# Up-projection's second K block as 64x64 quarters, turning ahead of the down-projection, and attention's sums turned by VectorE

## The chip, the cores and the metric

One NeuronCore of a Trainium2 chip runs the whole program in one launch. The metric is the device time of one execution in microseconds. TensorE (PE) multiplies matrices into PSUM, VectorE (DVE), ScalarE (ACT) and GpSimd (POOL) work beside it, SyncE (SP) mostly issues DMAs. Each runs its own instructions in order and waits for the others through semaphores.

## What is computed

Two transformer-like layers on `x` of 4 x 16 x 16 positions with 192 channels (1024 tokens), all in float32. Cut to what matters:

```python
x = x + conv_moe(ln_c(x))     # stage A: 8 experts 192->512->192, 2 of 8 per token, and a shared expert
t = t + ffn_moe(ln_t(t))      # stage B: 8 experts 192->768->192, 1 of 8 per token
x = x + attention(ln_c(x))    # 12 heads of 16, 4 images of 256 tokens, relative positions
t = t + ffn_moe2(ln_t(t))     # stage D: 8 experts 192->768->192, 2 of 8 per token

h = gelu(x @ w1[e] + b1[e]);  y = h @ w2[e] + b2[e]        # one expert
probs = softmax(q @ k.T * scale + rel_h + rel_w);  out = (probs @ v) @ proj_w + proj_b
```

## The kernel before

The stages follow one another. **A mixture-of-experts stage** (A, B, D) norms the tokens, finds each token's experts, gives every token a slot, and works in tiles of 128 slots: 20 tiles in A, 12 in B, 20 in D. A tile is two halves of 64 slots, each of one expert. GpSimd's `tiles` gathers a tile's 128 rows from DRAM by an indirect DMA (`fetch`, L544), four tiles ahead at most, and scatters the results (`store`, L556); both are on its one queue, in the order fetch(j + 4), store(j).

TensorE's `experts` does for each tile: `tile_xt` (L833 to L836) turns the gathered rows, so that channels lie on partitions: channels 0 to 127 as block 0, channels 128 to 191 and a row of ones (for the bias, made by `ones_col`) as block 1. `up` (L857) multiplies by the first layer: for each 128 hidden channels, half of the tile, K block c (128 rows, then 65 rows) and group g of 64 output rows one matmul of 64 columns. The two g go to the two column halves of the array and PSUM partitions. A float32 matmul shows as two passes in the trace. `down` (L872 for the first half's expert, L874 for the second's) multiplies by the second layer. The order in `step(j)` is up(j+1) first half, down(j) first half, turning of tile j+2, up(j+1) second half, down(j) second half. ScalarE's `gelu_tile` (L661) takes each half of the up-projection from PSUM at once, and `take_out` (L672) copies the second half's second-layer weights for the next tile. VectorE copies the tile's first-layer weights of both experts (`take_layer`, L1339: 128 rows and 65 rows of each), the turned channels (`take_channels`, L1344), and adds the second bias (L1365).

**Attention** works in 12 steps of 4 heads. In iteration k TensorE does `scores(k+1, p)` (L1059, two heads on two row halves of the array) and `scores_across(k, p)` (L1082) for p = 0, 1, then `over_back(k-3)` (L1113), `values(k-1)` (L1097, four heads on four column tiles of 32), `sums_across(k-2)` (L1106) and `maxima_across(k+1)` (L1069). VectorE finds the maxima of scores (L1477) and subtracts them from q through `less_max` (L1483), which needs `maxima_across`. The softmax' sums come as a 17th row of each head's values. Before, ScalarE copies the values and sums to SBUF (`outputs`, L746), TensorE turns them (`sums_across`), VectorE takes reciprocals (L1488), GpSimd spreads them over 32 columns (L625), TensorE turns them back (`over_back`), and VectorE multiplies (`normalise`, L1494). `project(b)` (L1120) after every third step applies the output projection of an image, and `add` (L1499) adds it to x. After the last step come stage D's front: norm, turning and gate products.

`keep_warm` (L774) multiplies by the identity to fill waits. The order of everything is written out by hand in the code; nothing reorders it.

## Time and profile before

| what | value |
|---|---|
| runs | 513.07 us median of 3 (512.41 to 513.16) |
| profiled execution | 512.57 us, of it 511.0 from first to last instruction |
| mean granted TensorE clock | 0.993 |
| busy: TensorE, VectorE, ScalarE, GpSimd | 95%, 57%, 33%, 36% of the span |
| chain that ended last | TensorE 82%, VectorE 8%, DMA 6% |
| its largest lines | L857 25%, L872 16% |
| stages (experts' part of A, B, D; attention) | 57 to 132, 166 to 231, 389 to 496; about 270 to 367 us |

A busy share of TensorE says little by itself, as neighbouring passes overlap; the distance between the starts of like blocks says what one costs. So the rows below give starts.

### The profile page before, as it was taken

The page shows a single profiled execution, that of the slowest core. Times are in us where ns is not written, and L with a number is a line of the kernel's source. Part 1 is how long each engine was busy: PE and PEld are TensorE (multiplying, and loading weights), DVE is VectorE, ACT ScalarE, POOL GpSimd, SP SyncE. Part 2 cuts the span into 40 slices and gives each one's busy share as a digit, 9 for nine tenths or more (in the row PEclk, how much of TensorE's full clock was granted, in tenths as well). Part 3 has the DMA queues.
Part 4 walks back from the last instruction along what each step waited for, and adds up shares of the span by engine and source line. Part 5 has one row for each costly group of instructions (what it writes and reads, how often), then busy time and mean ns, then how long its engine had stood idle before and what let it go on. Part 6 is the DMA issues. An engine that isn't in the chain of part 4 may idle for free.

```text
span 511.0 us, 18558 instructions
## 1 busy us (share of the span) xinstructions
PE 483.7 (95%) x7664; PEld 415.7 (81%) x7664; DVE 290.5 (57%) x758; ACT 169.4 (33%) x288; POOL 186.5 (36%) x306
## 2 busy tenths in 40 slices
PE   6999999999998999999999999997979999999995
PEld 5547899999987999999477667664869999999994
DVE  5463467676467656535434656653476556565644
ACT  2313143434020334335530443333103343434420
POOL 4523167675223455422700000111115355555420
PEclk9999999999999999999999999998998999999999
DMA  8999921212393111103154799910101111111116
GB/s 246 252 265 259 306 80 49 64 51 58 108 342 119 35 42 42 42 19 113 44 173 114 202 259 251 238 54 1 63 31 34 35 41 38 47 36 44 32 33 185
DMA packets 48005, 56.82 MB, mean 111 GB/s; under 512 B 5292, under 2 KB 39726, under 8 KB 47921
## 3 DMA queue, kind: packets, MB, share of 16 engines
q1 hardware_dynamic: 41700, 44.54, 32.3%
q0 software_dynamic: 4992, 10.23, 7.3%
q8 instruction: 62, 1.02, 0.9%
q10 hardware_dynamic: 1232, 0.89, 0.7%
q14 instruction: 19, 0.16, 0.1%
HBM read 42.66 MB, written 12.98 MB: 109 GB/s over the span
## 4 chain that ended last, share of the span: by engine, by line
PE 82%; DVE 8%; DMA 6%; issue 2%; SPq 1%; ACT 1%; POOL 0%; ACTq 0%; DVEq 0%; POOLq 0%
PE bank L857 25%; PE bank L872 16%; PE bank L1059 4%; PE bank L1082 4%; PE bank L774 3%; PE bank L916 3%; PE bank L918 3%; PE bank L1097 3%; PE bank L989 2%; PE bank L833 2%; PE bank L836 2%; PE bank L952 2%; DMA gather<-y_rows 2%; PE bank L1120 2%; DMA x<-in_x 1%
## 5 line engine op out<-in xcount | busy, mean ns | idle before, releaser
L857 PE MATMUL bank<-xt,arena 128*64 128x64 f32 (+1 forms) x3712 | 122.4, 221 | 1.1 <-DVE xt L1344 1.1
L857 PEld LDWEIGHTS bank<-xt,arena 128*64 128x64 f32 (+1 forms) x3712 | 120.8, 137 | 3.1 <-DVE xt L1344 1.5
L556 POOL DMA_INDIRECT y_rows<-gather,store_row x52 | 58.4, 1123 | 85.1 <-DVE gather L1365 80.4
L661 ACT ACTIVATE hidt<-bank 128x384 f32<-128x384 f32 (+1 forms) x104 | 46.7, 449 | 128.8 <-PE bank L857 124.7
L544 POOL DMA_INDIRECT gather<-x_rows,fetch_row x52 | 55.7, 1071 | 46.8 <-POOL fetch_row L541 31.1
L874 PE MATMUL bank<-arena,hidt 128*64 128x192 f32 x384 | 72.4, 327 | 0.0
L872 PE MATMUL bank<-w,hidt 128*64 x384 | 72.4, 326 | 0.0
L1339 DVE COPY arena<-w 128x768 f32 (+1 forms) x128 | 63.7, 557 | 13.8 <-issue 9.6
L774 PE MATMUL bank<-ident 128*128 128x128 f32 x528 | 67.2, 287 | 4.0 <-POOL token_at L514 4.0
L774 PEld LDWEIGHTS bank<-ident 128*128 128x128 f32 x528 | 63.9, 200 | 4.8 <-POOL token_at L514 4.0
L1365 DVE TENSOR_TENSOR gather<-bank,w_bias 64x192 f32<-64x192 f32 x64 | 22.7, 355 | 58.9 <-PE bank L874 58.5
L872 PEld LDWEIGHTS bank<-w,hidt 128*64 128x64 f32 x384 | 47.8, 137 | 5.1
L672 ACT ACTIVATE arena<-w 128x1152 f32 x32 | 37.2, 1164 | 36.3 <-DVE expert_of L1310 20.1
L874 PEld LDWEIGHTS bank<-arena,hidt 128*64 128x64 f32 x384 | 47.8, 137 | 0.0
L738 ACT ACTIVATE arena<-bank 128x512 f32<-128x512 f32 x48 | 26.0, 595 | 44.5 <-PE bank L1082 44.5
L1477 DVE TENSOR_REDUCE arena<-bank 128x2 f32<-128x512 f32 x48 | 30.9, 687 | 13.2 <-PE bank L1059 13.2
L874 PE MATMUL bank<-xn,hidt 128*64 128x192 f32 x160 | 32.3, 326 | 0.0
L872 PE MATMUL bank<-arena,hidt 128*64 x160 | 32.3, 326 | 0.0
L625 POOL COPY arena<-arena 128x256 f32<-128x256 f32 x12 | 4.9, 406 | 74.3 <-DVE arena L1488 74.3
L1059 PE MATMUL bank<-arena 48*128 48x256 f32 x192 | 27.2, 403 | 2.0 <-DVE arena L1477 2.0
L1082 PE MATMUL bank<-arena 49*128 49x256 f32 x192 | 25.0, 378 | 1.6 <-DVE arena L1483 0.8
L1344 DVE COPY xt<-bank 128x256 f32<-128x256 f32 x52 | 22.0, 424 | 7.3 <-PE bank L836 6.7
(187 smaller groups left out, 792.5 us busy)
## 6 DMA issues: line engine op xcount, KB each, us to landing
w<-in_w_b SPq DMA_DIRECT2D x8, 576.0 KB
w<-in_w_d SPq DMA_DIRECT2D x8, 576.0 KB
x_rows<-xn SPq DMA_DIRECT2D x20, 192.0 KB, 3.4
arena<-in_fc SPq DMA_DIRECT2D x8, 384.0 KB
w<-in_w_b SPq DMA_DIRECT2D x8, 384.0 KB
w<-in_w_d SPq DMA_DIRECT2D x8, 384.0 KB
xn<-y_rows SPq DMA_DIRECT2D x12, 192.0 KB, 3.4
q_rows<-w SPq DMA_DIRECT2D x3, 768.0 KB, 4.3
```

What stands on the lines that cost most here:

```text
L544: pool.indirect_dma_start(out=xs[u], out_offset=None, in_=x_rows, in_offset=bass.IndirectOffsetOnAxis(fetch_row[u][:, :], 0)).then_inc(til ...
L556: pool.indirect_dma_start(out=y_rows, out_offset=bass.IndirectOffsetOnAxis(store_row[u][:, :], 0), in_=y[u], in_offset=None).then_inc(stor ...
L661: act.activation(hidt[u][:, n * per:(n + 1) * per, :], h_ps[u][n][:, 0:per * P].rearrange("p (k t) -> p k t", t=P), ACT.Gelu).then_inc(s.h ...
L672: act.activation(s.tile_out[j % 2], s.w_out[:, ds(e, 1), :, :].rearrange("p o k c -> p (o k) c"), ACT.Copy).then_inc(tile_out_in, 1)
L774: pe.matmul(scratch[:, 0:P], ident[:, :], ident[:, :], start=True, stop=True)
L857: last = pe.matmul(h_ps[u][n][g * SEG:(g + 1) * SEG, k * P + half * SEG:k * P + (half + 1) * SEG], s.tile_w[u][half][0:rows, c, f:f + SEG] ...
L872: pe.matmul(y_banks[u][0:SEG, 0:C], hidt[u][:, k, 0:SEG], s.w_out[:, ds(e, 1), k, :], start=(k == 0), stop=(k == s.chunks - 1))
L874: last = pe.matmul(y_banks[u][SEG:P, 0:C], hidt[u][:, k, SEG:P], s.tile_out[u][:, k, :], start=(k == 0), stop=(k == s.chunks - 1))
L1059: last = pe.matmul(s_banks[(first + h) % 3][:, n * HW:(n + 1) * HW], q_ring[s % RING][rows, p, n * P:(n + 1) * P], k_ring[s % RING][rows, ...
L1082: last = pe.matmul(t_banks[(first + h) % 3][:, k * HW:(k + 1) * HW], k_ring[s % RING][rows, p, k * P:(k + 1) * P], q_less[s % 2][rows, p, ...
L1339: dve.tensor_copy(s.tile_w[u][half][0:rows, c, :], s.w_in[0:rows, c, ds(e, 1), :].rearrange("p o f -> p (o f)"))
L1477: dve.tensor_reduce(neg_max[s % 2][:, i // 2, :, 64 * (i % 2) + 3 * HD], s_banks[h % 3].rearrange("p (n k) -> p n k", n=QT), AX.X, ALU.max ...
```

## The change

**Experts.** The first-layer weights' rows 128 to 191 are kept in two halves of hidden channels, one on partitions 0 to 63 and one on 64 to 127 (`load_rest`: two DMAs of half the columns for one), and `tile_xt` turns channels 128 to 191 twice, to both partition halves, where before one was the row of ones. `up` now does the whole of block 0 first (the same matmuls), and then block 1 in matmuls of 64 rows by 64 columns: n chooses the row half, g the column half, so that four neighbouring matmuls lie on four quarters of the array and write two banks. It signals once, at its end. The bias goes into the Gelu: `gelu_tile` is 8 (A) or 12 (B, D) instructions of 64 columns with a bias from `tile_bias`, which VectorE fills (`take_bias`) after y. `step(j)` is up(j+1) whole, turning of tile j+2, down(j) whole. `take_layer` copies 128 rows of the whole and 128 rows of half the columns.

**Attention.** `outputs`, `sums_across`, GpSimd's spreading and `over_back` are gone. VectorE turns the values with their sums in 32x32 blocks out of PSUM (`turn_sums`), takes the reciprocals (`over_sums`), turns them back, spread over 32 columns (`widen`), and multiplies straight from PSUM (`normalise`). These stand between the maxima of a step. `values(k-1)` waits for `normalise(k-2)`, since both use the one bank of values. The projection of image b moves to iteration 3b + 4 with its addition, and stage D's first norms one iteration ahead; one projection is left after the loop.

```diff
+            def load_rest(s, up, e):
+                for n in range(2):
+                    sp.dma_start(s.w_in[1][n * REST:(n + 1) * REST, e, :],
+                                 a[up][e][P:C, n * s.width // 2:(n + 1) * s.width // 2]).then_inc(s.weights, 16)
...
             def gelu_tile(s, j, u):
+                per = s.chunks // 2
+                act.wait_ge(s.h_ps, j + 1)
+                act.wait_ge(s.first_bias, j + 1)
                 for n in range(2):
-                    act.wait_ge(s.h_ps, 2 * j + n + 1)
-                    per = s.chunks // 2
-                    act.activation(hidt[u][:, n * per:(n + 1) * per, :],
-                                   h_ps[u][n][:, 0:per * P].rearrange("p (k t) -> p k t", t=P), ACT.Gelu).then_inc(s.hidt, 1)
+                    for k in range(per):
+                        for half in range(2):
+                            own = slice(half * SEG, (half + 1) * SEG)
+                            last = act.activation(hidt[u][:, n * per + k, own], h_ps[u][n][:, k * P + half * SEG:k * P + (half + 1) * SEG],
+                                                  ACT.Gelu, bias=tile_bias[u][:, half, n * per + k:n * per + k + 1])
+                    last.then_inc(s.hidt, 1)
...
-                pe.matmul(dst[SEG:P, 1, :], ones_col[:, :], ident[:, :], start=True, stop=True)
+                pe.matmul(dst[SEG:P, 1, :], src[:, P:C], ident[:, :], start=True, stop=True)
...
+            def up(s, j, u):
+                pe.wait_ge(s.tile_xt, j + 1)
+                if j >= 2:
+                    pe.wait_ge(s.hidt, 2 * j - 2)
                 per = s.chunks // 2
+                for n in range(2):
+                    for k in range(per):
+                        for half in range(2):
+                            for g in range(2):
+                                f, own = (n * per + k) * P + g * SEG, slice(half * SEG, (half + 1) * SEG)
+                                pe.matmul(h_ps[u][n][g * SEG:(g + 1) * SEG, k * P + half * SEG:k * P + (half + 1) * SEG],
+                                          s.tile_w[u][half][0][:, f:f + SEG], xt[u][:, 0, own],
+                                          start=(k == 0 and half == 0), stop=False, skip_group_check=True)
                 for k in range(per):
                     for half in range(2):
-                        own = slice(half * SEG, (half + 1) * SEG)
-                        for c, rows in ((0, P), (1, REST + 1)):
-                            for g in range(2):
-                                f = (n * per + k) * P + g * SEG
+                        for g in range(2):
+                            for n in range(2):
+                                rows, f, own = slice(n * REST, (n + 1) * REST), k * P + g * SEG, slice(half * SEG, (half + 1) * SEG)
                                 last = pe.matmul(h_ps[u][n][g * SEG:(g + 1) * SEG, k * P + half * SEG:k * P + (half + 1) * SEG],
-                                                 s.tile_w[u][half][0:rows, c, f:f + SEG], xt[u][0:rows, c, own],
-                                                 start=(c == 0), stop=(c == 1))
+                                                 s.tile_w[u][half][1][rows, f:f + SEG], xt[u][rows, 1, own],
+                                                 start=False, stop=(k == per - 1 and half == 1), skip_group_check=True)
                 last.then_inc(s.h_ps, 1)
...
                 def step(j, u, first, left):
+                    if left >= 1:
+                        up(s, j + 1, 1 - u)
+                    if left >= 2:
+                        tile_xt(s, j + 2, u, False)
                     for n in range(2):
-                        if left >= 1:
-                            up(s, j + 1, 1 - u, n, first)
                         down(s, j, u, n)
-                        if n == 0 and left >= 2:
-                            tile_xt(s, j + 2, u, False)
...
             def values(s):
                 pe.wait_ge(c_exp, HEADS_A_STEP * (s + 1))
                 pe.wait_ge(c_v_pad, s // 3 + 1)
-                if s >= 1:
-                    pe.wait_ge(c_o, s)
-                if s >= 2:
-                    pe.wait_ge(c_over, s - 1)
+                if 1 <= s < STEPS - 1:
+                    pe.wait_ge(c_norm, s)
...
+            def take_bias(s, j, u):
+                for half in range(2):
+                    e = dve.snap(tile_expert[u][half], min_val=0, max_val=E - 1)
+                    last = dve.tensor_copy(tile_bias[u][:, half, 0:s.chunks], s.w_in_bias[:, ds(e, 1), :].rearrange("p o k -> p (o k)"))
+                last.then_inc(s.first_bias, 1)
...
+            def turn_sums(s):
+                dve.wait_ge(c_o_ps, s + 1)
+                dve.transpose(sums_turned[s % 2], values_at(s)).then_inc(c_turned, 1)
+
             def over_sums(s):
-                dve.wait_ge(c_sum_ps, s + 1)
-                dve.wait_ge(c_o, min(s + 2, STEPS))
-                dve.reciprocal(over_sum[s % 2], sums_at(s).rearrange("p (n j r) -> p n j r", n=QT, r=32)[:, :, :, HD]).then_inc(c_over, 1)
+                dve.wait_ge(c_turned, s + 1)
+                dve.reciprocal(over_sum[s % 2], sums_turned[s % 2].rearrange("p (b r) -> p b r", r=32)[:, :, HD]).then_inc(c_over, 1)
+
+            def widen(s):
+                dve.wait_ge(c_over, s + 1)
+                dve.transpose(over_wide[s % 2].rearrange("p (b r) -> p b r", r=32),
+                              over_sum[s % 2].rearrange("p (b o) -> p b o", o=1).broadcast_to([P, HW // 32, 32])).then_inc(c_wide, 1)
 
             def normalise(s):
-                dve.wait_ge(c_over_ps, s + 1)
+                dve.wait_ge(c_wide, s + 1)
...
-                dve.tensor_tensor(o_all[:, s % 3, :], o_sums[:, s % 3, :], over_bank(s)[:, 0:HW], ALU.mult).then_inc(c_norm, 1)
+                dve.tensor_tensor(o_all[:, s % 3, :], values_at(s), over_wide[s % 2], ALU.mult).then_inc(c_norm, 1)
```

Where instructions stand, at the places that matter (names: `xt`, `gather`, `hidt` and `bank` are the turned channels, gathered rows, hidden values and PSUM; `arena` and `w` hold weights, or attention's buffers).

TensorE in the middle of stage D, from the end of a tile's second down-projection on, before:

```order
L872 ISA
L872 MATMUL bank<-w,hidt 64x192
L874 MATMUL bank<-arena,hidt 64x192
L833 MATMUL bank<-ident,gather 64x128
L834 MATMUL bank<-ident,gather 64x128
L835 MATMUL bank<-ident,ones_col 64x128
L836 MATMUL bank<-ident,gather 64x128
L857 MATMUL bank<-xt,arena 64x64 x24
```

The same place after, from the whole up-projection on:

```order
L853 MATMUL bank<-xt,arena 64x64 x24
L861 MATMUL bank<-xt,arena 64x64 x24
L831 MATMUL bank<-ident,gather 64x128
L832 MATMUL bank<-ident,gather 64x128
L833 MATMUL bank<-ident,gather 64x128
L834 MATMUL bank<-ident,gather 64x128
L876 ISA
L876 MATMUL bank<-w,hidt 64x192
L878 MATMUL bank<-arena,hidt 64x192
```

The two runs of 24 matmuls that a down-projection separated (one half of the hidden channels each, both K blocks mixed) now follow each other, L853 for block 0 and L861 for block 1, with the turning behind them.

VectorE in one step of attention without a projection, before, from one subtraction of the maxima to the next:

```order
L1483 TENSOR_TENSOR arena<-arena,bank 128x512
L1488 RECIPROCAL arena<-bank 128x8
L1477 TENSOR_REDUCE arena<-bank 128x2 x4
L1494 TENSOR_TENSOR arena<-arena,bank 128x256
L1483 TENSOR_TENSOR arena<-arena,bank 128x512
```

And after:

```order
L1465 TENSOR_TENSOR arena<-arena,bank 128x512
L1469 STREAM_TRANSPOSE arena<-bank 128x256
L1459 TENSOR_REDUCE arena<-bank 128x2
L1473 RECIPROCAL arena<-arena 128x8
L1459 TENSOR_REDUCE arena<-bank 128x2
L1477 STREAM_TRANSPOSE arena<-arena 128x256
L1459 TENSOR_REDUCE arena<-bank 128x2
L1484 TENSOR_TENSOR arena<-bank,arena 128x256
L1459 TENSOR_REDUCE arena<-bank 128x2
L1465 TENSOR_TENSOR arena<-arena,bank 128x512
```

The transposes stand after the subtraction and after the second maximum; the product, which stood behind all four maxima, now stands behind the third.

TensorE after the last step's `scores_across`, before:

```order
L1113 MATMUL bank<-ident,arena 128x128 x2
L1097 MATMUL bank<-arena 32x256 x8
L1106 MATMUL bank<-ident,arena 128x128 x2
L1113 MATMUL bank<-ident,arena 128x128 x2
L1097 MATMUL bank<-arena 32x256 x8
L1106 MATMUL bank<-ident,arena 128x128 x2
L1120 MATMUL bank<-arena 128x192 x6
L766 MATMUL bank<-ident,xn 96x128 x4
```

And after:

```order
L1098 MATMUL bank<-arena 32x256 x16
L764 MATMUL bank<-ident,xn 96x128 x4
L783 MATMUL bank<-gated,gate_xt 128x8
L784 MATMUL bank<-gated,gate_xt 128x8
L764 MATMUL bank<-ident,xn 96x128 x2
L783 MATMUL bank<-gated,gate_xt 128x8
L784 MATMUL bank<-gated,gate_xt 128x8
L1107 MATMUL bank<-arena 128x192 x6
```

Both last blocks of values follow each other, and of the two projections after the loop one is left.

## Rows read from the trace of the kernel before

**Rows 1.** Stretches: length, busy us (instructions) of five engines, clock, DMA share, GB/s.

```profile
57.00:130.00 73.00, 72.11 (x1748) 67.89 (x1746) 49.65 (x133) 31.03 (x59) 45.78 (x69) 1.00 0.30 85
349.00:358.00 9.00, 6.41 (x50) 3.24 (x54) 2.70 (x11) 2.56 (x5) 1.52 (x3) 0.81 0.00 1
390.00:492.00 102.00, 101.47 (x2532) 96.89 (x2530) 58.68 (x132) 41.55 (x59) 50.95 (x72) 1.00 0.14 38
```

**Rows 2.** Timeline of TensorE, a tile of stage D: start us, us, engine, line.

```profile
474.70 1.57 PE L857 MATMUL bank<-xt,arena 128*64 128x64 f32 x48
...
476.09 0.33 PE L872 MATMUL bank<-w,hidt 128*64 x1
...
479.88 1.57 PE L857 MATMUL bank<-xt,arena 128*64 128x64 f32 x48
```

**Rows 3.** Timeline of GpSimd, gathers in stage A; idle before in brackets.

```profile
87.56 1.32 POOL L544 DMA_INDIRECT gather<-x_rows,fetch_row  x1 [0.76 <-DVE gather L1365]
...
98.59 1.13 POOL L544 DMA_INDIRECT gather<-x_rows,fetch_row  x1 [0.76 <-DVE gather L1365]
```

**Rows 4.** Timeline of VectorE, one attention step.

```profile
306.76 0.69 DVE L1483 TENSOR_TENSOR arena<-arena,bank 128x512 f32<-128x512 f32 x1 [1.39 <-PE bank L1069]
...
307.82 1.29 DVE L1477 TENSOR_REDUCE arena<-bank 128x2 f32<-128x512 f32 x2 [0.25 <-PE bank L1059]
...
309.73 1.29 DVE L1477 TENSOR_REDUCE arena<-bank 128x2 f32<-128x512 f32 x2 [0.62 <-PE bank L1059]
...
310.97 0.42 DVE L1494 TENSOR_TENSOR arena<-arena,bank 128x256 f32<-128x256 f32 x1
...
312.78 0.69 DVE L1483 TENSOR_TENSOR arena<-arena,bank 128x512 f32<-128x512 f32 x1 [1.38 <-PE bank L1069]
```

**Rows 5.** Timeline of TensorE, the same step.

```profile
308.56 1.14 PE L1059 MATMUL bank<-arena 48*128 48x256 f32 x8
...
310.49 0.44 PE L1113 MATMUL bank<-ident,arena 128*128 128x128 f32 x2
...
310.86 1.07 PE L1097 MATMUL bank<-arena 128*32 128x256 f32 x16
...
311.86 0.44 PE L1106 MATMUL bank<-ident,arena 128*128 128x128 f32 x2
...
312.14 0.60 PE L1069 MATMUL bank<-ident,arena 128*128 128x128 f32 x4
```

**Rows 6.** Timeline of TensorE from 310.860 to 310.884: what starts or runs in it.

```profile
310.86 0.42 PE L1097 MATMUL bank<-arena 128*32 128x256 f32 x4
```

**Rows 7.** Timeline of TensorE around the first turning of stage D.

```profile
389.40 0.28 PE L774 MATMUL bank<-ident 128*128 128x128 f32 x1
...
389.61 0.32 PE L833 MATMUL bank<-ident,gather 128*64 128x128 f32 x1
...
389.77 0.27 PE L833 MATMUL bank<-ident,gather 128*64 128x128 f32 x1
...
389.88 0.27 PE L836 MATMUL bank<-ident,gather 128*64 128x128 f32 x1
```

**Rows 8.** Groups by line and shape: count | busy us, mean ns | idle before.

```profile
L672 ACT ACTIVATE arena<-w 128x1152 f32 x32 | 37.2, 1164 | 36.3 <-DVE expert_of L1310 20.1 <-PE bank L874 16.2
```

**Rows 9.** Timeline of ScalarE: twelve copies with a pointer operand, and 64 columns alone.

```profile
229.44 6.33 ACT L704 ACTIVATE w<-arena,own_pair 96x256 f32<-96x256 f32 x12 [2.52 <-PE bank L874]
...
375.61 0.26 ACT L648 ACTIVATE eshifted<-shifted 128x64 f32<-128x64 f32 x1 [4.36 <-DVE shifted L1254]
```

**Rows 10.** Timeline of VectorE and TensorE, attention's third subtraction, last one, and end.

```profile
289.08 0.69 DVE L1483 TENSOR_TENSOR arena<-arena,bank 128x512 f32<-128x512 f32 x1 [1.17 <-PE bank L1069]
...
348.75 0.69 DVE L1483 TENSOR_TENSOR arena<-arena,bank 128x512 f32<-128x512 f32 x1 [1.39 <-PE bank L1069]
...
364.58 2.19 PE L1120 MATMUL bank<-arena 128*128 128x192 f32 x12
...
366.80 0.56 DVE L1499 TENSOR_TENSOR x<-x,bank 128x384 f32<-128x384 f32 x1 [1.36 <-PE bank L1120]
```

More of the change, by code:

```diff
@@ L125, in build @@
         xt = [sb(f"xt{u}", [P, 2, P]) for u in range(2)]
+        gate_xt = [sb(f"gate_xt{u}", [CH + 1, 2, P]) for u in range(2)]
+        tile_bias = [sb(f"tile_bias{u}", [P, 2, FB // P]) for u in range(2)]
+        fc1_bias, w1_bias = sb("fc1_bias", [P, E, FA // P]), sb("w1_bias", [P, E, FB // P])
         y = [gather2[:, DEPTH + u, :] for u in range(DEPTH)]
@@ L152, in carve, with carve_first @@
             return ap.rearrange(f"p ({' '.join(names)}) -> p {' '.join(names)}", **dict(zip(names, dims)))
-        tile_w_a = [[carve(tile_words, P, 2, FA) for _ in range(2)]]
+        def carve_first(words, f):
+            return carve(words, P, f), carve(words, P, f // 2)
+        tile_w_a = [[carve_first(tile_words, FA) for _ in range(2)]]
         hidt = [carve(hidt_words, P, FB // P, P) for _ in range(2)]
@@ L233, in build, with __init__ @@
         class Stage(Norm):
-            def __init__(self, name, eps, choices, tiles, width, w_in, w_out, bias, tile_w, tile_out, gate_w, gate_rows):
+            def __init__(self, name, eps, choices, tiles, width, w_in, w_in_bias, w_out, bias, tile_w, tile_out, gate_w, gate_rows):
                 super().__init__(name, eps)
@@ L1100, in values @@
                 last.then_inc(c_o_ps, 1)
-            def sums_across(s):
-                pe.wait_ge(c_o, s + 1)
-                for n in range(QT):
-                    last = pe.transpose(sums_at(s)[:, n * P:(n + 1) * P], o_sums[:, s % 3, n * P:(n + 1) * P], ident[:, :])
-                last.then_inc(c_sum_ps, 1)
-            def over_back(s):
-                pe.wait_ge(c_wide, s + 1)
-                for n in range(QT):
-                    last = pe.transpose(over_bank(s)[:, n * P:(n + 1) * P], over_wide[s % 2][:, n, :], ident[:, :])
-                last.then_inc(c_over_ps, 1)
             def project(b):
@@ L1334, in take_layer @@
                 if not first:
-                    dve.wait_ge(s.h_ps, 2 * j - 2)
+                    dve.wait_ge(s.h_ps, j - 1)
                 for half in range(2):
                     e = dve.snap(tile_expert[u][half], min_val=0, max_val=E - 1)
-                    for c, rows in ((0, P), (1, REST + 1)):
-                        dve.tensor_copy(s.tile_w[u][half][0:rows, c, :],
-                                        s.w_in[0:rows, c, ds(e, 1), :].rearrange("p o f -> p (o f)"))
+                    for c in range(2):
+                        dve.tensor_copy(s.tile_w[u][half][c], s.w_in[c][:, ds(e, 1), :].rearrange("p o f -> p (o f)"))
+            def take_bias(s, j, u):
[3 more added lines that the diff above has]
+                last.then_inc(s.first_bias, 1)
             def take_channels(s, j, u):
@@ L1554, in with_bias, with by_channel @@
         return np.concatenate([w, bias[None]], 0)
+    def by_channel(bias):
+        return bias.reshape(E, -1, P).transpose(2, 0, 1)
     qkv = with_bias(g["L1_conv_qkv_w"], g["L1_conv_qkv_b"])
```

168 lines of the change are left out of this document (73 added, 95 removed).

## The prediction

> **What bounds the kernel now.** I read the stretches first, then the timeline of TensorE in one tile of a mixture-of-experts stage, then the same for attention. Of stage D's 102 us TensorE is busy 101.47 at a full granted clock (1.00, the 2.4 GHz level), VectorE 58.68 and ScalarE 41.55 [rows 1]: in B and D the time is TensorE's instruction stream and nothing else. One tile of D lasts from 474.70 to 479.88, 5.18 us; half an up-projection runs from 474.70 to 476.09 for 48 passes, which are 24 pairs at 58 ns, the two passes of a pair on the two column halves of the array [rows 2]. Stage A looks the same (72.11 of 73.00 us busy, 3.65 us for each of 20 tiles [rows 1]), but GpSimd beside it is no freer: from gather to gather it needs (98.59 - 87.56) / 3 = 3.68 us, and what it waits for in between lies in its own chain [rows 3]. So A has two limits of one size. An attention step lasts 6.02 us on VectorE, from one subtraction of the maxima (306.76) to the next (312.78) [rows 4], and TensorE's blocks fill it nearly [rows 5].
>
> **The up-projection.** Of 96 passes a tile in B and D, the first K block keeps 48 (24 pairs, 24 x 58 ns = 1.39 us). The second block's 48 become 12 groups of four quarters. Does a group take 58 ns? Four passes on four column tiles start together, all four within 0.02 us, and end 0.42 after the first start [rows 6]; eight passes of 256 columns on two row halves take 1.14 us [rows 5], where one after the other they would need twice the four passes' time. Columns and rows each run side by side here, and I take it that both together do. Then the block falls from 1.39 to 0.70 us: -0.70 in B and D, and with 16 fours of 24 (512 columns for 768) -0.46 in A.
>
> Against it stands a change of the array's layout, twice a tile: whole rows, then row halves, then whole rows again. The nearest rows are one change of layout, from full width to column halves: the pass at 389.40 is followed at 389.61 and that at 389.77, where passes of this size follow at 0.11 (389.77 to 389.88). The change costs 0.10 + 0.05 = 0.15 us [rows 7], so 0.30 a tile. Bounds are 0 (if only a change in columns counts) and 0.18 each; I take 0.15, as this is the same sort of switch. The Trainium skill, TensorEngine Tiling (Array Packing), Key Properties, says that changing the tiling mode, not just the tile, drains the engine; it speaks against this change, and by it the 0.15 is paid both times. The trace agrees with its 0.21 for 0.11.
>
> So a tile of B and D goes from 5.18 to 5.18 - 0.70 + 0.30 = 4.78. For 12 + 20 = 32 tiles this is -0.40 x 32 = **-12.8 us**, from -11 (0.18) to -14.7 (0.12).
>
> *What has to stay hidden there.* ScalarE had two Gelus a tile and now has 12 of 64 columns with a bias, and TensorE signals it once, after the whole up-projection; from there to its own down-projection lie a turning, the down-projection of the tile before (together 5.18 - 2 x 1.39 = 2.40) and a whole up-projection. Its load is 12 c + 1.16 for the second expert's copy [rows 8] + about 0.25 for the register load and waits. c has two ends: twelve instructions with a pointer operand took 6.33 us for 256 columns each, 0.51 apart, 0.13 in proportion to 64; one of 64 columns alone took 0.26 [rows 9]. I take 0.20, since back to back they overlap: 3.8 of 4.78, hidden; above c = 0.28 it isn't. By the Trainium skill, ScalarE: Activation LUTs, What ACT_TABLE_LOAD costs, a pointer operand adds some 93 ns and neighbours overlap by as much, an estimate of 0.24 for c and 4.3 us a tile, hidden too. VectorE is busy 58.68 / 20 = 2.9 us a tile in D [rows 1]; two of its four weight copies lose half their columns and it gains two small copies of the biases; even at 3.4, with nothing saved, it is under 4.78. The bias copies stand behind the sums of y, before the next tile's weights; that pushes the turned channels' copy back by some 0.3 us, and about 1 us is left to the up-projection that waits for it.
>
> *Stage A.* TensorE would need 3.65 - 0.46 + 0.30 = 3.49, and GpSimd's cycle is 3.68 [rows 3]. GpSimd's work is unchanged, so in the middle of the stage its cycle stays the step. VectorE copies a quarter less beside it, which may shorten stretched gathers (1.32 and 1.13 in the rows): between 0 and 0.19 a cycle; half of it, for 14 cycles, is -1.4. At both ends, some six tiles in all, no gather is waited for and TensorE's 0.16 counts: -1.0. A gives **-2.4**, from -1 to -3.7.
>
> *Free edits.* Eight DMAs more in each set of weights are issued by SyncE ahead of stage A's store of the rows, with the same bytes; the shared experts' products cover them at A's start, attention's steps before D: nothing, and if that cover were gone the issue of eight loads, a few us, once a stage. Turning ahead of the down-projection only changes places within the tile: nothing, unless a gather is late, and then the down-projection is held up too.
>
> **Attention.** Per step TensorE loses the transposes back (310.49 to 310.86, 0.37) and those of the sums (311.86 to 312.14, 0.28) [rows 5], 0.65 in all. VectorE gains two 32x32-block transposes of 128x256. They aren't in this trace; the nearest row is its 128x256 product from PSUM, 0.42 [rows 4]. The ends are half of it and 0.8; I take 0.42. Counted from the subtraction's start (0): the first maximum can't start before 1.06 (307.82), since it waits for scores, so the first transpose and, from 0.6, up to 0.5 us are free. The third maximum waits for scores until 2.97 (309.73), which hides the reciprocal and the second transpose up to about 0.65. The new price is the product: it stands behind the third maximum, 2.97 + 0.61 (two maxima take 1.29) + 0.42 = 4.00, and TensorE's next values now wait for it (they overwrite the one bank that it reads). Queued behind that wait are the maxima's transposes and so VectorE's next subtraction. Values start at 4.05 where TensorE is free at 3.73 (310.49); before, 4.10. After them 1.00 for the block and 0.64 + 0.05 to the subtraction: 5.75 for 6.02. Of 0.65 us removed 0.27 arrives.
>
> The whole stretch, from the subtraction at 289.08 to the last addition to x at 366.80, took 77.72 us [rows 10]. Now: nine steps x 5.75 = 51.75, three projections within them (2.19 by the row, some 2.05 to the next block's start) = 6.15, and the end. There the old chain went through TensorE, ScalarE, VectorE and GpSimd for each of three steps and held one projection more. Now both last value blocks follow at 3.74 after the last subtraction; at the 1.2 GHz level, which the granted clock of 0.81 over 349 to 358 shows for a part [rows 1], they take 2 x 1.93 and end at 7.8. Then transposes, reciprocals and products of both (four times 0.42 less overlap, and 0.3): 9.7; the projection: 11.9; the addition at 12.0, for 366.80 - 348.75 = 18.05 before [rows 10]. Sum 51.75 + 6.15 + 12.0 = 69.9: **-7.8**. With transposes at twice the price and a projection at the low clock -3.5; with the full clock at the end -10.
>
> **Sum.** -12.8 - 2.4 - 7.8 = -23.0. The profiled execution took 512.57 us, 1.57 of it around its span of 511.0 and unchanged; the median of the runs is 513.07, 0.1% above. 512.57 - 23.0 = **489.6 us**, 483 to 498 by the bounds above.
>
> **Rivals.**
> *Quarters go two at a time* (slower). In the up-projection now 48 passes start in 1.39 us, 29 ns each, and no row shows more of them for long; four at 7 ns were a burst, followed by a long pass. If 29 ns is the rate at which passes start, the second block stays at 1.39 and the switches are paid for nothing: +0.30 x 32 + 0.30 x 20 - 7.8 = +7.8, 520.4 us. It decides from about 110 ns a group, where the quarters' gain no longer pays for switches and attention. The Trainium skill, TensorE: Matmul & The Clock Gate, has start-to-start never below about 25 ns however small the pass; as a rule for the whole array that would be 100 ns a group, 511 us as an estimate; the four starts within 0.02 us speak against that reading. 8%.
> *No switch cost between whole and half rows*: 0.30 x 32 more, A held by GpSimd: 480.0. 8%.
> *Attention gives nothing* (the product still later, or slow transposes): 497.4. 6%.
> *ScalarE becomes the bound*: at c = 0.33 a tile of B and D takes 12 x 0.33 + 1.4 = 5.36, +5.8 in all, A some +2: 512.6, no change. Nothing in the rows reaches it for 64 columns. 4%.
> That the edits don't do what they say: GpSimd in A is that case, and is in the sum.
>
> **How the numbers follow.** The forecast has 74%. Faster by over 0.2% (about what a measurement of this kernel can tell from no change): 74 + 8 + 6 = 88%. Within: ScalarE's 4%. Slower: 8%. The range goes from 479.5, which takes in the case without switches, to 499, which takes in attention without gain; 12% of rivals and the tails of the forecast lie outside.
>
> **What would show it.** In D: the distance from one up-projection to the next, 4.78; its last 48 passes in 0.70; two gaps of 0.15 around them; no wait of TensorE for ScalarE. In A: TensorE idle before the turning, for a gather, about 0.1 to 0.2 a tile. In attention: 5.75 from subtraction to subtraction, TensorE waiting 0.3 us for the product before values, transposes near 0.42; 12 us from the last subtraction to the last addition. It is wrong if groups of four take over 80 ns, if Gelus follow at over 0.28, or if a transpose takes over 0.6.

## The result, and the profile after

The changed kernel took 494.23 us (median of 4 runs, 491.0 to 495.47) beside 512.74 of the kernel before: a ratio of 0.963, interval 0.958 to 0.968. Two repeats on other occasions gave 0.968 (0.965 to 0.972) and 0.969 (0.966 to 0.972). So it is faster by 15.6 to 18.5 us, inside the range, where 23 were forecast. The first profiled execution took 491.0 us (span 489.3, mean clock 1.00), the fastest of all of this kernel; the repeats' profiles took 495.8 and 497.7.

Busy time by stretch, in the columns of [rows 1], first profile: the middle of stage A, and stage D.

```profile
57.00:130.00 73.00, 71.67 (x1764) 61.70 (x1761) 53.81 (x175) 52.15 (x180) 42.74 (x70) 1.00 0.21 61
374.00:473.00 99.00, 97.91 (x2573) 89.69 (x2572) 58.98 (x178) 74.12 (x260) 49.59 (x76) 1.00 0.15 41
```

TensorE still fills D. ScalarE's share has nearly doubled (74.12 for 41.55 in [rows 1]) and stays beside it. TensorE's timeline of one tile of D, which answers to [rows 2]:

```profile
441.45 1.57 PE L853 MATMUL bank<-xt,arena 128*64 128x64 f32 x48
442.94 0.93 PE L861 MATMUL bank<-xt,arena 64*64 64x64 f32 x48
443.80 0.32 PE L831 MATMUL bank<-ident,gather 128*64 128x128 f32 x1
...
446.24 1.57 PE L853 MATMUL bank<-xt,arena 128*64 128x64 f32 x48
```

4.79 us from up-projection to up-projection, for 5.18. The first block takes 1.49 to the start of the second (1.39 of passes, 0.10 of change), the 48 quarter passes 0.86 with the change back. ScalarE's timeline beside it, where twelve Gelus take 2.56 us (0.21 each), with its idle time for TensorE in brackets:

```profile
443.94 2.56 ACT L669 ACTIVATE hidt<-bank,tile_bias 128x64 f32<-128x64 f32 x12 [1.02 <-PE bank L861]
```

VectorE in an attention step, to set beside [rows 4], and the wait of TensorE in it:

```profile
302.44 0.69 DVE L1465 TENSOR_TENSOR arena<-arena,bank 128x512 f32<-128x512 f32 x1 [1.03 <-PE bank L1072]
303.05 0.44 DVE L1469 STREAM_TRANSPOSE arena<-bank 128x256 f32<-128x256 f32 x1
...
304.78 0.43 DVE L1477 STREAM_TRANSPOSE arena<-arena 128x256 f32<-128x256 f32 x1
...
306.02 0.41 DVE L1484 TENSOR_TENSOR arena<-bank,arena 128x256 f32<-128x256 f32 x1
...
308.28 0.69 DVE L1465 TENSOR_TENSOR arena<-arena,bank 128x512 f32<-128x512 f32 x1 [1.24 <-PE bank L1072]
```

```profile
306.58 1.07 PE L1098 MATMUL bank<-arena 128*32 128x256 f32 x16 [0.33 <-DVE arena L1484]
```

5.84 us from subtraction to subtraction here (5.83 in most steps) for 6.02, the transposes at 0.44 and 0.43, and 0.33 of waiting for the product. The end of attention, from the last subtraction to the last addition, answers to the last rows of [rows 10]: 10.35 for 18.05 us.

```profile
341.56 0.69 DVE L1465 TENSOR_TENSOR arena<-arena,bank 128x512 f32<-128x512 f32 x1 [1.03 <-PE bank L1072]
...
351.91 0.56 DVE L1489 TENSOR_TENSOR x<-x,bank 128x384 f32<-128x384 f32 x1 [1.74 <-PE bank L1107]
```

The whole span in pieces, from such starts (a stage from its first turning to the last sum of y; "again" are the second profiles of either kernel):

| piece, us | before | before again | changed | changed again |
|---|---|---|---|---|
| ahead of A | 56.7 | 56.8 | 56.8 | 56.8 |
| A | 75.3 | 74.3 | 73.7 | 73.7 |
| A to B | 34.2 | 34.0 | 33.0 | 33.1 |
| B | 64.1 | 64.1 | 60.4 | 60.7 |
| B to the third subtraction | 58.9 | 58.9 | 58.9 | 58.8 |
| attention, to the last addition | 77.7 | 77.8 | 69.0 | 69.0 |
| to D's first turning | 22.8 | 22.7 | 22.4 | 23.9 |
| D | 105.6 | 105.6 | 98.5 | 98.6 |
| after the last sum of y | 15.8 | 15.7 | 16.5 | 19.4 |
| span | 511.0 | 510.1 | 489.3 | 494.1 |

The edited pieces repeat to 0.3 us, but for A of the kernel before: in its first profile one tile there took 4.20 us for 3.60, so 0.6 of the 1.0 between the two is a stall. What differs between these two executions of the changed kernel lies in two pieces that it doesn't touch: the way into D (+1.5) and the end (+2.9). There the chain of waits shows, in the kernel before, and in the changed kernel's second profile (start us, us, what):

```profile
495.97 2.35 DMA y_rows<-gather,store_row
...
499.82 3.60 DMA gather<-y_rows
...
503.56 4.23 PE bank L966 x24
```

```profile
475.39 3.40 DMA y_rows<-gather,store_row
...
480.30 3.90 DMA gather<-y_rows
...
484.34 6.62 PE bank L969 x24
```

The last store takes 1.05 us longer, the rows come back 0.3 later, and the mixing of the rows takes 6.62 for 4.23: 3.7 us. TensorE's timeline tells the rest: in the second profile it stood idle 4.15 us ahead of the mixing, and its pairs of passes then follow some 0.64 apart until 489.49, and 0.33 apart at full clock. The granted clock was 0.51 over 484.3 to 489.5, the 1.2 GHz level. On the way into D it is the same: 40 idle passes take 6.34 us where they took 4.71 at full clock, and the first turning stands behind them. In the first profile the last store took 3.17 us already and TensorE stood idle 3.52 ahead of the mixing, which yet ran at full clock (4.30 us; the last of the rows below). So the idle time alone doesn't decide it.

```profile
369.74 6.34 PE L772 MATMUL bank<-ident 128*128 128x128 f32 x40
...
484.34 0.98 PE L969 MATMUL bank<-xn,tile_w 128*128 128x192 f32 x2 [4.15 <-DMA gather<-y_rows]
485.11 0.85 PE L969 MATMUL bank<-gather,tile_w 128*128 128x192 f32 x2
485.75 0.85 PE L969 MATMUL bank<-xn,tile_w 128*128 128x192 f32 x2
...
489.49 0.49 PE L969 MATMUL bank<-xn,tile_w 128*128 128x192 f32 x2
```

```profile
481.88 0.56 PE L969 MATMUL bank<-xn,tile_w 128*128 128x192 f32 x2 [3.52 <-DMA gather<-y_rows]
```

### The profile page after: what moved, and what is told of

It reads as the page before. It is cut to its first block, busy times and chain, and to the rows that moved or that the text cites. A ratio compares the mean times of both kernels' runs of the same rounds, so it can differ in the third digit from the quotient of the medians.

```text
span 489.3 us, 19137 instructions
## 1 busy us (share of the span) xinstructions
PE 461.2 (94%) x7612; PEld 385.0 (79%) x7612; DVE 298.7 (61%) x886; ACT 234.9 (48%) x716; POOL 172.7 (35%) x293
## 4 chain that ended last, share of the span: by engine, by line
PE 79%; DVE 9%; DMA 6%; issue 3%; ACT 1%; SPq 1%; POOL 1%; ACTq 0%; DVEq 0%; POOLq 0%
PE bank L876 17%; PE bank L853 13%; PE bank L861 8%; PE bank L1062 5%; PE bank L831 4%; PE bank L919 3%; PE bank L921 3%; PE bank L772 3%; PE bank L992 2%; PE bank L1085 2%; PE bank L1098 2%; PE bank L834 2%; PE bank L955 2%; PE bank L1107 2%; DMA y_rows<-gather,store_row 2%
## 5 line engine op out<-in xcount | busy, mean ns | idle before, releaser
L669 ACT ACTIVATE hidt<-bank,tile_bias 128x64 f32<-128x64 f32 x544 | 116.8, 340 | 50.1 <-PE bank L861 50.0
L563 POOL DMA_INDIRECT y_rows<-gather,store_row x52 | 60.6, 1165 | 79.5 <-DVE gather L1343 74.5
L876 PE MATMUL bank<-w,hidt 128*64 x384 | 67.4, 326 | 0.1
L878 PE MATMUL bank<-arena,hidt 128*64 128x192 f32 x384 | 67.4, 327 | 0.0
L853 PEld LDWEIGHTS bank<-xt,arena 128*64 128x64 f32 x1856 | 60.1, 138 | 7.4 <-DVE xt L1322 6.3
L853 PE MATMUL bank<-xt,arena 128*64 128x64 f32 x1856 | 61.9, 223 | 2.7 <-DVE xt L1322 2.7
L1311 DVE COPY arena<-w 128x768 f32 (+1 forms) x128 | 52.9, 474 | 14.4 <-issue 12.7
L876 PEld LDWEIGHTS bank<-w,hidt 128*64 128x64 f32 x384 | 51.6, 137 | 6.3 <-issue 0.2
L878 PEld LDWEIGHTS bank<-arena,hidt 128*64 128x64 f32 x384 | 51.6, 137 | 0.0
L1343 DVE TENSOR_TENSOR gather<-bank,w_bias 64x192 f32<-64x192 f32 x64 | 22.7, 355 | 47.0 <-PE bank L878 46.6
L861 PE MATMUL bank<-xt,arena 64*64 64x64 f32 x1856 | 36.7, 223 | 0.0
L861 PEld LDWEIGHTS bank<-xt,arena 64*64 64x64 f32 x1856 | 30.9, 134 | 2.8
```

The source lines that it names most:

```text
L563: pool.indirect_dma_start(out=y_rows, out_offset=bass.IndirectOffsetOnAxis(store_row[u][:, :], 0), in_=y[u], in_offset=None).then_inc(stor ...
L669: last = act.activation(hidt[u][:, n * per + k, own], h_ps[u][n][:, k * P + half * SEG:k * P + (half + 1) * SEG], ACT.Gelu, bias=tile_bias ...
L853: pe.matmul(h_ps[u][n][g * SEG:(g + 1) * SEG, k * P + half * SEG:k * P + (half + 1) * SEG], s.tile_w[u][half][0][:, f:f + SEG], xt[u][:, 0 ...
L861: last = pe.matmul(h_ps[u][n][g * SEG:(g + 1) * SEG, k * P + half * SEG:k * P + (half + 1) * SEG], s.tile_w[u][half][1][rows, f:f + SEG], ...
L876: pe.matmul(y_banks[u][0:SEG, 0:C], hidt[u][:, k, 0:SEG], s.w_out[:, ds(e, 1), k, :], start=(k == 0), stop=(k == s.chunks - 1))
L878: last = pe.matmul(y_banks[u][SEG:P, 0:C], hidt[u][:, k, SEG:P], s.tile_out[u][:, k, :], start=(k == 0), stop=(k == s.chunks - 1))
```

## The experiments

**The kernels again.** Both unaltered; the changed one twice, the second time beside the last experiment below.

> The changed kernel once more, unaltered. Its profiled execution had TensorE's granted clock at 1.00 throughout and took 491.0 us; three others, at a mean of 0.989 to 0.992, took 493.6 to 495.5. Theory: the 3 to 4 us between them are a stretch at the 1.2 GHz level around the end of attention, where the kernel before had one too (0.81 over 349 to 358 us), so a profile at a mean below 1.00 shows a stretch of lower clock there and the rest of the stages at the lengths of the first profile (A 73.7, B 60.4, D 98.5 us from the first turning to the last addition of a bias). Rival: the stages themselves vary by 1 us each at full clock.

495.83 us, 0.968 (0.965 to 0.972). The stages are as in the first profile (table). The low clock isn't at attention's end but ahead of D and over the last mixing. In this profile the rival falls, and of the theory the place was wrong; a third profile, at the end of this section, has the low clock in attention too.

> The kernel before once more, unaltered, for a second profile of it. The forecast took its rows from one execution, in which the clock was low at attention's end (18.06 us from the last subtraction to the last addition) and high over the last mixing (15.83 us from the last addition of a bias to the end). Theory: the work between repeats to 0.1 us (A 75.3, B 64.1, D 105.6, an attention step 6.02), but the place of the low clock doesn't, so that attention's end is 16.7 here (as in the kernel with the experts' part alone, at full clock) or the last part takes 17 us or more. Rival: the places are the kernel's own: 18.1 and 15.8 again, and the low clock over the last mixing came with the change.

511.6 us. Attention's end takes 18.13 us, the last part 15.73, and TensorE is idle 2.75 us ahead of the mixing, which ran at full clock. The theory falls for these two profiles: in both the low clock lies at attention's end and ahead of D, and the end is undisturbed. It isn't so in every execution: the other run beside this one had a mean clock of 1.000 and took 508.6 us. TensorE's timeline, the first pass of the mixing:

```profile
502.62 0.56 PE L966 MATMUL bank<-xn,tile_w 128*128 128x192 f32 x2 [2.75 <-DMA gather<-y_rows]
```

**Each part alone.** The experts' part is the changed kernel with attention of before:

```diff
-            for k in range(STEPS):
-                exps(k)
+            for k in range(STEPS + 1):
+                if k < STEPS:
+                    exps(k)
+                if k >= 1:
+                    outputs(k - 1)
...
```

> The experts' part alone (quarters, turning ahead of the down-projection, biases in the Gelu), attention as before. By the terms of the prediction, B and D -12.8 and A -2.4: 497.5 us. Theory after the profile: the turning ahead of the down-projection isn't free, since in the second tile of each stage the up-projection has to wait for its own turned channels (0.53 us of idle time, and the turning itself no longer inside the first up-projection), 0.75 us in each of three stages: A -1.6, B -3.7, D -7.1 us by the lengths of the stages, -12.4 in all, so 500 us. Rival: attention's edits help the experts too (the clock, the queues), then a tile of D is longer than 4.79 us here.

0.978 (0.973 to 0.983), 11.2 us off the 512.3 before. Ahead of A this profile has a stretch of 20 us at the 1.2 GHz level (67.1 us to A, for 56.8), which bears on no stage behind it. The stages are A 73.7, B 60.3, D 98.5, a tile of D 4.79: the experts' gain doesn't hang on attention's part. Attention's end takes 16.65 us here at full clock, so 1.4 of the 18.05 in [rows 10] were the low clock. The last mixing is partly at the low clock here too, after 2.80 us of idle time (5.83 us for 4.23).

> Attention's part alone (sums turned by VectorE, one projection a step earlier), the experts as before. By the prediction -7.8: 505 us. Theory after the profile: a step of 5.83 us for 6.02, and 10.35 from the last subtraction to the last addition to x, the stretch from the third subtraction to the end 69.0 for 77.7: -8.7, 504 us. Rival: the end is shorter only because the clock stayed at the 2.4 GHz level in that execution; then, with a lower clock around it, the end takes 12 us or more and the stretch 71 or more.

0.995 (0.992 to 0.998): 2.8 us, which with the experts' 11.2 makes 14.0 of the 16.5 that both gave beside the same runs of the kernel before. Yet the stretch from the third subtraction to the last addition takes 69.0, 8.7 less than before, with 10.35 at the end. Most is given back further on: B +1.5 (its second tile's rows came late: turned 4.04 us after the first, 2.64 before), the way into D +1.1, the end +3.6 (19.4), this with the kernel before's own experts. The chain of waits at the end:

```profile
488.01 3.42 DMA y_rows<-gather,store_row
...
496.71 6.72 PE bank L948 x24
```

**The start of a stage.** The second tile's turning between the first tile's two blocks:

```diff
+                if between:
+                    between()
...
-                up(s, 0, 0)
-                tile_xt(s, 1, 1, True)
+                up(s, 0, 0, lambda: tile_xt(s, 1, 1, True))
```

> The changed kernel, but in each expert stage the second tile is turned between the first tile's two K blocks. Theory: the two first up-projections of D start 3.60 us apart in the changed kernel, 2.41 for the up-projection and 1.19 for turning and the wait for the channels' copy; now they start 2.85 apart (2.41 + 0.44), so each stage is 0.75 us shorter, 2.2 us in all: 488.8 at full clock. Rival: the time is lost at the next tile anyway, because the third tile's channels, the weights' copies or a gather aren't there yet: stages as long as in the changed kernel, 491.

TensorE's timeline at D's start, in the changed kernel and here:

```profile
375.48 1.62 PE L853 MATMUL bank<-xt,arena 128*64 128x64 f32 x48 [0.53 <-DVE xt L1322]
...
377.89 0.32 PE L831 MATMUL bank<-ident,gather 128*64 128x128 f32 x1
...
379.08 1.62 PE L853 MATMUL bank<-xt,arena 128*64 128x64 f32 x48 [0.53 <-DVE xt L1322]
```

```profile
376.98 1.62 PE L853 MATMUL bank<-xt,arena 128*64 128x64 f32 x48 [0.53 <-DVE xt L1323]
378.43 0.28 PE L831 MATMUL bank<-ident,gather 128*64 128x128 f32 x1
...
379.83 1.62 PE L853 MATMUL bank<-xt,arena 128*64 128x64 f32 x48
```

3.60 has become 2.85, and 2.90 in A 2.27. Of the two waits of 0.53 one is gone. B gained nothing there (3.74 and 3.80): its second tile waits for its rows. A as a whole is 0.6 shorter, D only 0.2, since one later tile took 5.12 for 4.79. The mechanism is shown in A and D; the median (494.23, 0.964, 0.961 to 0.968) can't tell such a sum from none.

**What a quarter costs.**

```diff
-                for k in range(per):
+                for n in range(2):
+                    for k in range(per):
...
-                            for n in range(2):
```

> The changed kernel with the second K block's passes in another order: first all quarters of the upper row half, then all of the lower one; the same 48 passes a tile. Theory: four quarters run together only when passes that follow one another lie on different quarters, so pairs run here, 24 x 58 ns: the last 48 passes take 1.39 for 0.70 us, a tile of D 5.49 for 4.79, some +0.70 x 32 + 0.46 x 20 = +31 us in all (A then bound by TensorE): 522 to 526. Rival: passes of the other row half are started ahead of their turn, and the tile stays at 4.79: 491 to 496.

TensorE's timeline of a tile of D, from one up-projection to the next:

```profile
433.55 1.57 PE L853 MATMUL bank<-xt,arena 128*64 128x64 f32 x48
435.05 1.44 PE L861 MATMUL bank<-xt,arena 64*64 64x64 f32 x48
436.42 0.32 PE L831 MATMUL bank<-ident,gather 128*64 128x128 f32 x1
...
438.86 1.57 PE L853 MATMUL bank<-xt,arena 128*64 128x64 f32 x48
```

515.5 us. The same 48 passes take 1.37 with the change back, for 0.86, and the tile 5.31 for 4.79. So four passes run together only in the order in which four neighbours lie on four quarters. (n chooses the PSUM bank as well as the row half, so in the new order neighbours also keep to one bank; this run can't tell the one from the other.) Pairs were cheaper than I thought, +0.51 for +0.70: some 51 ns a pair of 64-row passes if the change back costs the same, not 58. That is why the time lies below the 522 to 526 expected.

```diff
-                for k in range(per):
+                for k in [*range(per), *range(per)]:
```

> The changed kernel with the second K block's quarters passed twice (the second block then counts twice in the sums, so the outputs are others), 96 quarter passes a tile of B and D for 48. It prices a quarter apart from the change of layout: theory, 12 more groups of four at 58 ns, a tile of D 4.79 + 0.70 = 5.49 us, and the remaining 0.26 between 4.79 and 4.53 are the two changes of layout. Rival: a group of four is dearer than 58 ns and the change of layout cheaper: a tile above 5.55 (80 ns a group gives 5.75).

The same view:

```profile
411.27 1.57 PE L853 MATMUL bank<-xt,arena 128*64 128x64 f32 x48
412.77 1.66 PE L861 MATMUL bank<-xt,arena 64*64 64x64 f32 x96
414.36 0.32 PE L831 MATMUL bank<-ident,gather 128*64 128x128 f32 x1
...
416.79 1.57 PE L853 MATMUL bank<-xt,arena 128*64 128x64 f32 x48
```

5.52 us a tile where nothing stalls: 12 more groups for 0.73, 61 ns each. That leaves 0.86 - 0.73 = 0.13 for the change back, and 0.10 for the change there. (In all 533.9 us, more than the groups make: nearly a third of the tiles of D have a stall of 0.4 us or more, part of it put down to TensorE's own issuing.)

**The product's place.** VectorE's product ahead of the third maximum:

```diff
-                if k + 1 < STEPS:
-                    maxima(k + 1, 2)
                 if k >= 2:
                     normalise(k - 2)
+                if k + 1 < STEPS:
+                    maxima(k + 1, 2)
```

> The changed kernel with VectorE's product (normalise) ahead of the third maximum instead of behind it. In the changed kernel TensorE stands 0.33 us before each block of values for this product, a step takes 5.83 us. Theory: the wait is the product's place alone; with it ahead, values start when scores and logits are done, steps take 5.50 (5.83 - 0.33), and over the nine steps from the third subtraction on the stretch to the last addition falls from 69.0 to about 66. Rival: the third maximum, now 0.35 later, holds up the scores behind it (three banks of scores), and the step stays at 5.8.

490.64 us, 0.962 (0.957 to 0.967). Steps take 5.43, the stretch 65.7 for 69.0. In a step, on VectorE's timeline and then on TensorE's, the product is done in good time and the values follow the logits without a wait:

```profile
310.64 0.42 DVE L1484 TENSOR_TENSOR arena<-bank,arena 128x256 f32<-128x256 f32 x1
...
313.27 0.69 DVE L1465 TENSOR_TENSOR arena<-arena,bank 128x512 f32<-128x512 f32 x1
```

```profile
310.61 1.03 PE L1085 MATMUL bank<-arena 49*128 49x256 f32 x8
311.57 1.07 PE L1098 MATMUL bank<-arena 128*32 128x256 f32 x16
```

**Stage A's bound.** The bias copies behind the next tile's channels:

```diff
                         take_channels(s, j + 2, u)
+                    if j >= 1 and left >= 1:
+                        take_bias(s, j + 1, 1 - u)
...
-                    if left >= 2:
-                        take_bias(s, j + 2, u)
```

> The changed kernel with VectorE's two bias copies of a tile behind the next tile's weights and channels instead of ahead of them. It asks what sets stage A's step of 3.49 and 3.59 us by turns (3.54 on average). Theory: VectorE, whose chain of sums of y, biases, weights and channels makes TensorE wait 0.12 us for the channels at every second tile; with the biases out of that chain (0.6 us) each step is TensorE's own 3.49 and A takes 73.7 - 18 x 0.05 = 72.8 us. Rival: GpSimd's chain of gather and store, which shows 3.54 too; then A stays at 73.7 and TensorE waits elsewhere.

TensorE's timeline in the changed kernel: the up-projection follows the last pass of the down-projection at 0.16 and 0.28 us by turns.

```profile
78.50 0.33 PE L878 MATMUL bank<-xn,hidt 128*64 128x192 f32 x1
78.66 1.12 PE L853 MATMUL bank<-xt,tile_w 128*64 128x64 f32 x32
...
81.97 0.33 PE L878 MATMUL bank<-xn,hidt 128*64 128x192 f32 x1
82.25 1.15 PE L853 MATMUL bank<-xt,arena 128*64 128x64 f32 x32
```

With the biases later it follows at 0.15 or 0.16 each time, steps are 3.44 to 3.48, A takes 72.9. GpSimd's gathers then start 3.48 apart, so its 3.54 was no bound either. The theory holds for A. (The run took 497.3 us in all, with the low clock at attention's end, ahead of D and over the last mixing.)

**The end.**

```diff
-            keep_warm(28)
+            keep_warm(40)
```

> The changed kernel with 40 idle products instead of 28 on TensorE between the last expert and the mixing of the last rows, 9.3 us for 6.5. Theory: in the changed kernel TensorE stands 3.5 to 4.2 us there for the gather of the rows, and in most executions the clock goes down in it (0.50 over the mixing, its pairs of passes 0.64 apart for 0.33); with the gap under 1.5 us the mixing stays at 0.33 apart and the end, from the last addition of a bias, takes 16.5 us for 19.4; median 2 to 3 us below the changed kernel's 495.8. Rival: the clock goes down whatever TensorE does at that time, and the end stays at 19.

TensorE's timeline at the end:

```profile
473.31 9.20 PE L772 MATMUL bank<-ident 128*128 128x128 f32 x80
484.03 0.56 PE L969 MATMUL bank<-xn,tile_w 128*128 128x192 f32 x2 [1.52 <-DMA gather<-y_rows]
484.43 0.49 PE L969 MATMUL bank<-gather,tile_w 128*128 128x192 f32 x2
```

The mixing runs at full clock and the end takes 17.0. That a shorter idle gap keeps the clock up over the mixing is thus supported, by one profile here and one below (1.25 us idle), but not shown: of the twelve profiles with 2.75 to 4.15 us idle there, nine have the low clock over the mixing and three (2.75, 2.79 and 3.52) don't. The median, 494.22 (0.968, 0.964 to 0.972), shows no gain that it could tell; of the 2 to 3 us expected I can't claim more than the profile shows.

**All four together** (the biases later in A alone), with the changed kernel beside it.

> Four edits on the changed kernel together: the second tile turned between the first tile's K blocks in each stage, the bias copies behind the channels in stage A alone, the product ahead of the third maximum, and 40 idle products for 28 ahead of the last mixing. If the gains found one by one add up: fill -0.75 in A and D and 0 to -0.75 in B (its second tile waits for a gather), bias copies -0.8, attention -3.4, the end 0 to -2.4: 5.7 to 8.9 us below the changed kernel of the same call, some 487 where that takes 494. Rival: what is saved in one place makes the clock go down in another, and less than 4 us is left.

> The changed kernel unaltered, beside the one with the four edits and the kernel before on one chip, so that both are compared on the same runs. Theory: 0.968 of the kernel before, within 0.004, as in its first repeat; the stages at 73.7, 60.5 and 98.5 us, attention's stretch at 69.0, and what varies from run to run is where TensorE's clock is at the 1.2 GHz level. Rival: the first repeat's chip was the cause of its 495.8, and the median here is near 491.

488.23 us beside 495.27 and 510.91: 0.955 (0.952 to 0.958) of the kernel before, and 7.0 below the changed kernel. In its profile A takes 72.5, B 60.2, attention's stretch 65.7, D 97.8, the end 16.9. It beats both kernels. The changed kernel repeated its ratio, 0.969, but not its stages: its profile, 497.7 us, has A at 74.5 (one tile took 4.20 us), attention's stretch at 70.3 with 11.64 at the end, where the low clock is back, and the end at 19.8.

## Why the prediction was right or wrong

*The tile of B and D: right.* 4.79 against 4.78. Groups of four 61 ns for 58, the two changes 0.10 and 0.13 to 0.16 for 0.15 each, Gelus 0.21 for 0.20, hidden. By the Trainium skill, TensorEngine Tiling (Array Packing), Key Properties, a change of the tiling mode drains the engine. The trace agrees so far as each of the two changes has its price, 0.10 and 0.13. The rival with quarters two at a time falls: 48 passes in 0.73 us start 15 ns apart. (The forecast's bound of -14.7 for these tiles counted 0.12 a change, which no row gives.)

*"Turning ahead of the down-projection only changes places within the tile: nothing": wrong.* This is the step that failed in the experts. It holds in the middle of a stage, and not at its start, where no down-projection lies between the second tile's turning and its up-projection. Before, that turning stood between two halves of the first up-projection, which hid the copy of the channels; now the second up-projection comes 1.19 us after it, 0.75 more than the turning costs. D gave 7.1 for 8.0, of which this 0.75 is most. B gave 3.7 for 4.8; there the turning isn't the only cause, as B's second tile waits for its rows and another place for the turning gained nothing. Together -10.8 for -12.8.

*Stage A: too much, and for the wrong reason.* 1.6 us against the first profile of before and 0.6 against the second, for 2.4; in the third profile of the changed kernel, with its tile of 4.20 us, A took 74.5 and gave nothing against the second. The step before was put at 3.65, the stretch in [rows 1] divided by 20. In TensorE's timeline of before the first halves of the up-projections start 3.60 apart in most tiles:

```profile
70.10 1.15 PE L857 MATMUL bank<-xt,arena 128*64 128x64 f32 x32
...
73.70 1.15 PE L857 MATMUL bank<-xt,tile_w 128*64 128x64 f32 x32
```

With the forecast's own terms that is 3.60 - 0.46 + 0.30 = 3.44, which is what the run with the biases later took. The changed kernel took 3.54 on average, so a step gained 0.06, and the start of the stage cost 0.6. I had GpSimd's cycle as the bound, and TensorE waiting ahead of the turning. It waits ahead of the up-projection, for VectorE, whose two bias copies I had weighed in B and D alone.

*Attention: right, with two small misses that offset each other.* Step 5.83 for 5.75, the wait 0.33 for 0.3, transposes 0.44 for 0.42. The end was put at 12.0 with half of it at the low clock: it is 11.6 in the four profiles with the low clock there and 10.35 in the other seven of the new attention. With the low clock in both kernels the stretch fell by 7.4 (77.7 to 70.3), and at full clock in both by 7.3 (76.3, with the experts' part alone, to 69.0), for 7.8. The 8.7 of the table sets a low end beside a full one; 1.4 of it is the clock's, not the chain's.

*"1.57 of it around its span and unchanged", and no term for the pieces that aren't edited: the larger miss.* The first two profiles of the changed kernel have no low clock in attention, where the forecast kept one; the third has it there again. But the clock goes down elsewhere in the second and third, ahead of D and over the last mixing: these two pieces make 4.5 us between the first two profiles, most of it the clock's, and that is most of what lies between 491.0 and the medians of 494 to 496. The last store takes longer than before in all three (3.17 to 3.44 us for 2.35). With attention's part alone these two pieces took back 4.7 of 8.7 us.

*What stays open:* why the last store takes longer. Bandwidth in 40 slices from 1 us ahead of the last sum of y to 5 us behind it, of the kernel before, of the changed one's second profile, and with the experts' part alone:

```profile
GB/s 0 0 0 0 0 0 0 0 0 430 143 82 0 0 0 0 0 0 0 0 0 0 430 133 93 0 0 0 0 0 0 0 0 0 31 97 92 97 317 369
```

```profile
GB/s 0 0 0 0 0 0 0 0 0 461 133 62 0 0 0 0 0 0 109 0 0 0 430 113 72 0 0 31 0 0 10 0 0 0 0 0 0 0 0 0
```

```profile
GB/s 109 0 0 0 0 0 0 0 0 461 133 62 0 0 0 0 0 0 0 0 0 0 430 154 72 0 0 0 0 0 0 0 0 0 26 148 154 159 307 343
```

The last burst that begins with 430 is the last store's. In the changed kernel a single transfer of instructions (109) starts 0.6 us ahead of it, and a last part of the store's rows (31 and 10) lands some 0.4 and 0.9 us after the rest; the store takes 3.40 us for 2.35. In the kernel before there is none in these 6 us, and with the experts' part alone it comes 3.3 us ahead of that burst (109 in the first slice), before the store ahead of it; there the last store takes 2.35 too. All fourteen profiles fall in line: in the eleven with attention's new part the transfer starts 1.0 to 1.1 us after the last store was issued, and the store takes 3.06 to 3.57; in the three without it starts 1.7 to 3.5 us ahead of the issue, and the store takes 2.35. In the eleven the store's last packet starts 0.6 us after the transfer has ended, whether that took 0.89 or 1.38. So the transfer's place comes with attention's part. That the store's rows wait behind it fits well, but no run moved the transfer alone. Open too is what decides whether the clock falls over the mixing, as it stayed up once after 3.52 us of idle time and fell once after 2.80.

## What to carry to other kernels

A step that is free in the middle of a software pipeline has to be priced again at its first tile, where the work that hides it isn't there yet. Passes on quarters of the array paid here only in the order in which neighbours lie on different quarters (4.79 us a tile for 5.31), and each visit cost two changes of layout, 0.10 and 0.13 us. A gain read beside a low clock belongs partly to the clock: ask where TensorE will stand idle next, and look at the end of the kernel before you book it.

## What the hardware showed that was not expected

Two passes of 64 rows by 64 columns on one row half took some 51 ns a pair, an estimate from 48 passes in 1.37 us with the change back; two of 128 rows took 58. Four on four quarters took 61. In eleven profiles a transfer of instructions that started some 1.1 us into an indirect store, just ahead of its rows, went with a store of 3.06 to 3.57 us, for 2.35 in the three profiles without. And the time after an idle stretch of TensorE can cost more than the stretch itself: after 2.8 to 4.2 us of it the last mixing ran at the 1.2 GHz level for much of its time in nine profiles (5.8 to 7.0 us for 4.2), while it kept full clock in three with 2.75, 2.79 and 3.52 us idle, and in two with 1.25 and 1.52.
